# State-space tables computed by VectorE alone, left factors as four products, and matmuls that alternate tiles of TensorE

**Trace summary.** One profiled execution on the slowest core, in us unless ns is written; L12 is line 12 of the kernel. 1 busy time (PEld: TensorE's weight loads), 2 busy tenths in 40 slices (PEclk: granted clock), 3 DMA queues, 4 the chain that ended last, 5 costly groups with the idle time before them and its releaser, 6 DMA issues. The chain is left out here.

```text
span 694.9 us, 10344 instructions
## 1 busy us (share of the span) xinstructions
PE 495.8 (71%) x3828; PEld 464.2 (67%) x3828; DVE 484.8 (70%) x1259; ACT 283.2 (41%) x506; POOL 182.0 (26%) x211
## 2 busy tenths in 40 slices
PE   0004053138888989899895357949999999997895
PEld 0004043137878888888785356949999999997895
DVE  7999987286696696786678567516655555557776
ACT  1040221256477677768667143103444444331110
POOL 5769800100000000000000767700000000027773
PEclk9999999977999999999997567979999999999898
DMA  7900202472510120110000232272466665234443
GB/s 268 400 0 2 46 3 55 107 117 75 120 24 1 24 23 1 24 21 3 1 1 0 76 129 92 98 172 58 102 154 150 151 155 138 58 85 131 144 130 114
DMA packets 43013, 60.00 MB, mean 86 GB/s; under 512 B 11864, under 2 KB 37209, under 8 KB 42584
## 3 DMA queue, kind: packets, MB, share of 16 engines
q1 hardware_dynamic: 34728, 43.72, 22.3%
q0 software_dynamic: 7808, 15.67, 9.5%
q10 hardware_dynamic: 432, 0.02, 0.0%
HBM read 32.19 MB, written 27.26 MB: 86 GB/s over the span
## 5 line engine op out<-in xcount | busy, mean ns | idle before, releaser
L392 PE MATMUL psK<-pw_re,l_re 64*32 64x64 f32 x512 | 25.2, 311 | 95.1 <-DVEq L344 95.1
L392 PEld LDWEIGHTS psK<-pw_re,l_re 64*32 64x32 f32 x512 | 22.5, 149 | 95.6 <-DVEq L344 95.6
L1423 ACT ACTIVATE silu_g<-psGU 128x384 f32<-128x384 f32 (+1 forms) x64 | 33.9, 531 | 118.1 <-PE psGU L1493 118.1
L1138 POOL DMA_INDIRECT expert_rows<-ring,slot_in x48 | 52.2, 1088 | 93.2 <-DVEq L708 75.9
L1286 POOL DMA_INDIRECT ring<-expert_out,slot_out x24 | 25.1, 1047 | 173.4 <-DMA expert_out<-y_out 166.4
L1306 DVE TENSOR_TENSOR act_a<-silu_g,psGU 128x384 f32<-128x384 f32 (+1 forms) x64 | 38.5, 601 | 38.0 <-ACT silu_g L1423 37.8
L1491 PE MATMUL psGU<-job_x_hi,sh_w 128*128 128x384 f32 x128 | 47.8, 374 | 20.7 <-DVE act_a L1306 12.8
L612 POOL DMA_DIRECT2D H<-in_ln_bias x8 | 10.4, 1302 | 169.4 <-ACT xn L779 169.4
L797 ACT ACTIVATE g<-psF,b 128x384 f32<-128x384 f32 x64 | 37.6, 588 | 37.9 <-PE psF L916 37.8
L914 PE MATMUL psG<-sh_w,w 128*128 128x384 f32 x128 | 45.1, 352 | 10.8 <-DVE sh_w L632 10.7
L914 PE MATMUL psF<-h_hi,w 128*128 128x384 f32 x128 | 46.5, 364 | 4.8 <-DVE h_lo L663 3.1
(11 more groups left out here) (240 smaller groups left out, 1622.7 us busy)
## 6 DMA issues: line engine op xcount, KB each, us to landing
expert_rows<-H SPq DMA_DIRECT2D x10, 768.0 KB, 18.6
xin<-expert_rows SPq DMA_DIRECT2D x8, 960.0 KB, 11.4
expert_out<-y_out SPq DMA_DIRECT2D x16, 480.0 KB, 4.0
raw<-in_ex_w SPq DMA_DIRECT2D x8, 768.0 KB, 7.5
H<-in_ln_bias POOLq DMA_DIRECT2D x8, 384.0 KB, 7.5
out<-H SPq DMA_DIRECT2D x8, 384.0 KB, 2.8
raw<-in_raw_w SPq DMA_DIRECT2D x1, 2304.0 KB, 11.4
ssm_kernel<-k_out SPq DMA_DIRECT2D x16, 128.0 KB, 2.1
```

Source lines behind the costliest of these rows:

```text
L392: pe.matmul(out, l_re[r, h].rearrange("p c a -> p (c a)"), pw_re[r, h, 0:NB], start=True, stop=False)
L1138: G.indirect_dma_start(out=xs[:, :], out_offset=bass.IndirectOffsetOnAxis(ap=slot_in[:, k, b * TB + t:b * TB + t + 1], axis=0), in_=z_stag ...
L1423: A.activation(silu_g[par][:, 0:w], psGU[:, 2 * par, 0:w], ACT.Silu).then_inc(silu_ready, 1)
```

**Old kernel.**

| what | value |
|---|---|
| time, median of 3 | 695.76 us (695.24 to 695.91) |
| the profiled execution: time, span | 696.65 us, 694.9 us |
| busy share of the span: PE, DVE, ACT, POOL | 71%, 70%, 41%, 26% |
| the last `psK` matmul starts at | 122.5 us |
| K and `txt` loads of row 0 are issued from | 126.64 us |
| granted TensorE clock, mean of the span | 0.938 |

**Computes.**

```python
dt = exp(log_dt)                                  # (256,)
A = -exp(inv_A_real) + 1j * A_imag                # (256, 64)
dtA = A * dt[:, None]
dA = (1 + dtA / 2) / (1 - dtA / 2)
C_term = C * B[None]                              # (8, 256, 64), C is the input x
V = exp(log(dA)[:, :, None] * arange(256))        # powers of dA
h = 2 * einsum('chn,hnl->chl', C_term, V).real    # (8, 256, 256)
h = concatenate([h, txt], axis=1)                 # (8, 384, 256)
h = h + attn(layernorm(h))                        # retention, feed-forward, two layernorms
h = h + moe(layernorm(h))                         # 8 experts, top 2, and a shared one
```

**Modification.** The host layout and the mathematics stay. GpSimd no longer takes part in the tables, but for two memsets of the zeroth powers. VectorE makes z to z^8 in arrays that hold a power's 128 features side by side, squares z^8 three times to z^64, and multiplies B by it three times (`be`, 4 powers). The work then goes by 4 groups of 32 features per half. For each, VectorE makes the three levels of right factors and the left factors as four separate products of C with the parts of B·z^(64a) (`l4`, 1024 elements per partition each), which TensorE sums in PSUM by four matmuls instead of two; in the last group the four are added to two on VectorE. Successive matmuls go to 8 different tiles of TensorE: row half, then column group. Loads are cut into quarters, as the halves of the partitions hold other features, and are issued by two queues; `txt` is loaded into `H` during the state-space stage, and the K tiles of one batch row by one load each, all issued one after the other. In the diff removed lines are left out, as they stand in the kernel above.

```diff
--- before.py
+++ after.py
@@ -27,11 +27,9 @@
 HP = S_SSM // 2
 HC = 16
 NCHUNK = HP // HC
...
+GH = 32
+GROUPS = HP // GH
 LEVELS = (8, 16, 32)
...
+        pw_re = sb("pw_re", [P, HP, NB])
+        pw_im = sb("pw_im", [P, HP, NB])
+        w_re = sb("w_re", [P, 3, HP])
+        w_im = sb("w_im", [P, 3, HP])
+        be_re = sb("be_re", [P, NA, HP])
+        be_im = sb("be_im", [P, NA, HP])
+        zt_re = sb("zt_re", [P, 8, HP])
+        zt_im = sb("zt_im", [P, 8, HP])
+        g_re = sb("g_re", [P, HP, NA])
+        gn_re = sb("gn_re", [P, HP, NA])
+        gn_im = sb("gn_im", [P, HP, NA])
+        l4 = [sb(f"l4_{j}", [P, 2, GH, B, NA]) for j in range(4)]
+        tv = [sb(f"tv{j}", [P, HP * 4]) for j in range(4)]
+        sq8_re = sb("sq8_re", [P, HP, 4])
+        sq8_im = sb("sq8_im", [P, HP, 4])
+        sq_re = sb("sq_re", [P, GH * NB // 4])
+        sq_im = sb("sq_im", [P, GH * NB // 4])
...
+        V, A = nc.vector, nc.scalar
+        def group(g):
+            return slice(g * GH, (g + 1) * GH)
+        def channel(k, j):
+            return (k // (NCHUNK // 2)) * P + j * 64 + (k % (NCHUNK // 2)) * HC
+        def quarters(sp, tile, src, done):
+            for j in range(2):
+                for half in range(2):
+                    sp.dma_start(tile[64 * j:64 * j + 64, ..., 64 * half:64 * half + 64],
+                                 src[64 * half:64 * half + 64, 64 * j:64 * j + 64]).then_inc(done, 16)
...
         @block.sync
         def _(sp):
...
+            for j in range(2):
+                sp.dma_start(dt_bc[64 * j:64 * j + 64, :].rearrange("p (f h) -> p f h", f=2),
+                             io["log_dt"].rearrange("o (f j h) -> j o f h", f=2, j=2)[j].to_broadcast([64, 2, 64]))\
+                    .then_inc(dt_loaded, 16)
+            quarters(sp, a_im, io["a_im"], im_loaded)
+            quarters(sp, be_im[:, 0, :], io["b_ri"][1], b_loaded)
+            for j in range(2):
+                for half in range(2):
+                    sp.dma_start(c_in[64 * j:64 * j + 64, :, 64 * half:64 * half + 64, :].rearrange("p r h c -> p r (h c)"),
+                                 io["c_ri"][64 * half:64 * half + 64, :, 64 * j:64 * j + 64, :].rearrange("p r h c -> p r (h c)"))\
+                        .then_inc(c_loaded, 16)
             sp.dma_start(raw[:], io["raw_w"]).then_inc(raw_loaded, 16)
             sp.wait_ge(zero_made, 1)
@@ -210,64 +149,61 @@
             w = xs_flat.shape[1] // ZERO_PARTS
             for j in range(ZERO_PARTS):
                 sp.dma_start(xs_flat[:, j * w:(j + 1) * w], zero).then_inc(zeroed, 16)
+            sp.wait_ge(zeroed, 16 * ZERO_PARTS)
+            sp.dma_start(H[:].rearrange("p (b t) d -> p b t d", t=TB)[:, :, TB - 1, :], io["txt"].rearrange("b s d -> s b d"))\
+                .then_inc(txt_loaded, 16)
             for k in range(NCHUNK):
                 sp.wait_ge(evac, 2 * (k + 1))
...
+                for j in range(2):
+                    h0 = channel(k, j)
                     dst = scratch[h0:h0 + HC].rearrange("(g j) c (a b) -> (j c a) g b", j=4, b=NB)
...
+                    sp.dma_start(dst, k_out[:, k % 2, j, :].rearrange("p (g b) -> p g b", b=NB)).then_inc(stored[k % 2], 16)
             for q in range(2):
                 sp.wait_ge(stored[q], 16 * NCHUNK)
             sp.wait_ge(raw_loaded, 16)
...
+            sp.wait_ge(txt_loaded, 16)
...
         @block.scalar
         def _(act):
+            quarters(act, inv_a, io["inv_a"], inv_loaded)
+            quarters(act, be_re[:, 0, :], io["b_ri"][0], b_loaded)
+            act.wait_ge(dt_loaded, 32)
+            A.activation(dt_bc[:], dt_bc[:], ACT.Exp).then_inc(exps, 1)
+            act.wait_ge(inv_loaded, 64)
+            A.activation(inv_a[:], inv_a[:], ACT.Exp).then_inc(exps, 1)
+            act.wait_ge(eighth, 1)
+            for x, z in ((pw_re, zt_re), (pw_im, zt_im)):
+                A.activation(x[:, :, 1:9], z[:].rearrange("p k h -> p h k"), ACT.Copy).then_inc(low_made, 1)
+            for z, sq in ((zt_re, sq8_re), (zt_im, sq8_im)):
+                A.activation(sq[:], z[:, 4:8, :].rearrange("p k h -> p h k"), ACT.Square).then_inc(squared8, 1)
+            act.wait_ge(b_powers, 1)
+            for out, x, s in ((g_re, be_re, 2.0), (gn_im, be_im, -2.0), (gn_re, be_re, -2.0)):
+                A.activation(out[:], x[:].rearrange("p a h -> p h a"), ACT.Copy, scale=s).then_inc(g_made, 1)
+            def squares(s):
+                g, w = divmod(s, 2)
+                w = LEVELS[1 + w]
+                act.wait_ge(level, 2 * (2 * g + 1 + s % 2))
+                for x, sq in ((pw_re, sq_re), (pw_im, sq_im)):
+                    A.activation(sq[:, 0:GH * w // 2].rearrange("p (h k) -> p h k", h=GH), x[:, group(g), w // 2 + 1:w + 1],
+                                 ACT.Square).then_inc(squared, 1)
             def evacuate(k):
+                for j in range(2):
+                    act.wait_ge(summed, 2 * (k + 1))
                     if k >= 2:
                         act.wait_ge(stored[k % 2], 32 * (k // 2))
+                    A.activation(k_out[:, k % 2, j, :], psK[:, j, k % 4, 0:HC * NB // 4], ACT.Copy).then_inc(evac, 1)
+            for g in range(GROUPS):
+                squares(2 * g)
+                squares(2 * g + 1)
+                if g:
+                    evacuate(2 * g - 2)
+                    evacuate(2 * g - 1)
+            evacuate(NCHUNK - 2)
+            evacuate(NCHUNK - 1)
...
         @block.vector
         def _(dve):
@@ -275,18 +211,32 @@
             def link(ins):
                 n[0] += 1
...
+                return ins.then_inc(dve_c, 1)
+            def wait(back=0):
+                dve.wait_ge(dve_c, n[0] - back)
+            def multiply(t, ore, oim, are, aim, bre, bim):
+                link(V.tensor_tensor(t[0], are, bre, ALU.mult))
+                link(V.tensor_tensor(t[1], aim, bim, ALU.mult))
+                link(V.tensor_tensor(t[2], are, bim, ALU.mult))
+                link(V.tensor_tensor(t[3], aim, bre, ALU.mult))
+                wait(2)
+                link(V.tensor_tensor(ore, t[0], t[1], ALU.subtract))
+                wait(1)
+                link(V.tensor_tensor(oim, t[2], t[3], ALU.add))
+            def square(t, ore, oim, are, aim):
+                link(V.tensor_tensor(t[0], are, are, ALU.mult))
+                link(V.tensor_tensor(t[1], aim, aim, ALU.mult))
+                link(V.scalar_tensor_tensor(out=oim, in0=are, scalar=2.0, in1=aim, op0=ALU.mult, op1=ALU.mult))
+                wait(1)
+                link(V.tensor_tensor(ore, t[0], t[1], ALU.subtract))
             dve.wait_ge(exps, 2)
...
+            dve.wait_ge(im_loaded, 64)
             link(V.scalar_tensor_tensor(out=u[:], in0=inv_a[:], scalar=-0.5, in1=dt_bc[:], op0=ALU.mult, op1=ALU.mult))
             link(V.scalar_tensor_tensor(out=v[:], in0=a_im[:], scalar=0.5, in1=dt_bc[:], op0=ALU.mult, op1=ALU.mult))
@@ -304,96 +254,128 @@
             wait()
             link(V.reciprocal(s4[:], s4[:]))
             wait()
...
+            link(V.tensor_tensor(zt_re[:, 0, :], s1[:], s4[:], ALU.mult))
+            link(V.scalar_tensor_tensor(out=zt_im[:, 0, :], in0=v[:], scalar=2.0, in1=s4[:], op0=ALU.mult, op1=ALU.mult))
             wait()
...
+            square([x[:, 0:HP] for x in tv], zt_re[:, 1, :], zt_im[:, 1, :], zt_re[:, 0, :], zt_im[:, 0, :])
+            for k in (2, 4):
+                t = [x[:, 0:HP * k].rearrange("p (k h) -> p k h", k=k) for x in tv]
+                top = [x[:, k - 1:k, :].to_broadcast([P, k, HP]) for x in (zt_re, zt_im)]
+                wait()
+                multiply(t, zt_re[:, k:2 * k, :], zt_im[:, k:2 * k, :], zt_re[:, 0:k, :], zt_im[:, 0:k, :], *top)
+            wait()
+            dve.sem_inc(eighth, 1)
+            t = [x[:, 0:HP] for x in tv]
+            square(t, w_re[:, 0, :], w_im[:, 0, :], zt_re[:, 7, :], zt_im[:, 7, :])
+            wait()
+            square(t, w_re[:, 1, :], w_im[:, 1, :], w_re[:, 0, :], w_im[:, 0, :])
+            wait()
+            square(t, w_re[:, 2, :], w_im[:, 2, :], w_re[:, 1, :], w_im[:, 1, :])
+            dve.wait_ge(b_loaded, 128)
+            for a in range(1, NA):
+                wait()
+                multiply(t, be_re[:, a, :], be_im[:, a, :], be_re[:, a - 1, :], be_im[:, a - 1, :], w_re[:, 2, :], w_im[:, 2, :])
+            wait()
+            dve.sem_inc(b_powers, 1)
+            dve.wait_ge(low_made, 2)
+            def right_level(g, i, parts):
+                w, h = LEVELS[i], group(g)
+                half, even = slice(w // 2 + 1, w + 1), slice(w + 2, 2 * w + 1 if w < NB // 2 else 2 * w, 2)
+                below, odd = slice(w, 2 * w - 1, 2), slice(w + 1, 2 * w, 2)
+                ne = w // 2 if w < NB // 2 else w // 2 - 1
+                half = slice(half.start, half.start + ne)
+                if i == 0:
+                    dve.wait_ge(squared8, 2)
+                    sq = [x[:, h, 0:ne] for x in (sq8_re, sq8_im)]
+                else:
```

(200 more changed lines are left out.)

47 lines of the change are left out of this document (removed).

**Predicted.** VectorE was taken to bound the kernel until 117 us; 31 us off its path plus 1.5 from the tail made about 32 us, so 664 us was predicted, range 657 to 673.

**Effect.** The edit saved 4.4% of the run time.

The changed kernel takes 665.62 us (median of 4, 664.81 to 666.50) against 695.84 us: a ratio of 0.9562, 95% interval 0.9541 to 0.9583, 30.2 us less. The profiled executions have spans of 663.1 and 694.9 us.

What follows compares the result with a forecast made beforehand.

Steps and rivals of the forecast that it cites:

- VectorE's pace without GpSimd: State-space tables: without GpSimd, VectorE needs about 1 ns an element and 0.07 us an operation, ending near 86 us instead of 117.
- The groups: VectorE's tables in four groups of 32 features: about 15 us each, 63 us with the two last additions.
- The setup: VectorE's work before the groups (z, eight powers, z^64, powers of B): ends near 23 us.
- TensorE: the step that failed: State-space matmuls, 128 a chunk instead of 64: at 50 ns each, two chunks need 13 us, inside VectorE's 15.
- the danger: Alternating tiles doubles a matmul to 100 ns: 26 us a group, TensorE ends near 131 us, 704 us total; slower given 0.04.
- The tail: From VectorE's end to the first statistics: shrinks from 13.5 to about 12 us, with `txt` already there.

**Why the prediction was right, and where its steps missed.**

**Main cause.** The kernel went from 695.84 to 665.62 us because VectorE, on which the attention stage waits, finished the state-space tables 29.8 us earlier, at 87.4 us instead of 117.2. Two things made that. GpSimd no longer works beside it: with 52 GpSimd multiplications that nothing reads put beside the new tables, VectorE ended 41.7 us later and the kernel took 707.85 us. And the new form costs VectorE less: when in the kernel before VectorE made the tables of all eight chunks itself, without GpSimd, it ended at 110.4 us (688.66 us in all), and the new form takes it from there to 87.4.

**The sum by parts.** Taking GpSimd out of the old chunks freed VectorE of 27 us of stretching and gave it 20.7 us more work, net 6.8 us. The tables of the new form start 2.3 us earlier than in that kernel without GpSimd's chunks (25.6 instead of 27.8 us), and take 61.9 us instead of 82.6. Elements are nearly the same (46,848 per partition against 48,896), operations are 138 instead of 296. At 0.07 us an operation and 1.04 ns an element that is 11 and 2 us, an estimate from durations in these traces; the remaining 7.5 us would be waits between dependent operations, by subtraction, which no run shows on their own. 6.8 + 2.3 + 20.7 is the 29.8 us.

**VectorE's pace without GpSimd.** The prediction took 0.07 us an operation and about 1 ns an element, 63 us for the four groups, and VectorE done near 86 us. The groups took 61.9 us, and the end was 87.4 us. That step was right. As the reason it named GpSimd's stretching of VectorE's operations alone; by the parts above that is 6.8 of the 29.8 us once VectorE makes the two chunks too, and most of the gain is the new form, which its sum holds without saying so. The Trainium skill's GPSIMD Engine Reference, section Key points, says that GpSimd shares its SBUF interfaces with VectorE and contends with VectorE instructions that have two SBUF inputs; the 0.42 us of a 256-element operation alone and 1.25 us beside GpSimd agree.

**The setup.** VectorE's work ahead of the four groups was put at 23 us, without a row for it, and ended at 25.2. VectorE started at 7.77 us instead of 4.81: the loads are cut into quarters, ScalarE's queue issues eight of them until 5.90 us, and only then come its table load and the two exponentials that VectorE waits for. This term was mis-sized by 2 us.

**TensorE: the step that failed.** The prediction held that TensorE has room for twice the matmuls: at the 50 ns each of the kernel before, two chunks would take 13 us, inside VectorE's 15. It took that rate from an order that sends two matmuls after each other to one tile, and it named alternating tiles as the danger that might double it to 100 ns (TensorE's end near 131 us, though its own terms, a first group ready at 38 us, three groups of 25.6 and a last one of 12.8, give 128). Both were off. With alternating tiles 64 matmuls take 2.04 us, 32 ns each, but a pause of about 2 us follows, so a group takes 15.5 us and not 13, more than VectorE's 14.8. That VectorE still never waited for TensorE is partly luck: the faster bursts, which the prediction did not have, paid for most of the pauses. And the danger lay on the other side. With the row half outermost and the four matmuls that sum into one output in a row on one tile, one took 108 ns, TensorE needed 28 us a group, VectorE waited 22.8 us for it, and the kernel took 701.00 us, all of the gain lost. With two in a row, in the last group of that kernel, it was 45 ns. So four unsummed products are affordable only because they don't follow each other on one tile. The Trainium skill's page TensorE: Matmul & The Clock Gate, section Part 3: Packing small matmuls, says that weight loads overlap with matmuls in flight only when the row group differs. The order that alternates the row halves is the fastest here, as that would have it, but 45 and 108 ns were both measured within one row half, so the difference between those two has another cause than the row group, and it stays open.

**Unsummed products.** They were not priced on their own. With the sums made by VectorE in every group, it ended 7.55 us later and the kernel took 675.06 us, so they are worth 7.55 us on VectorE and about 9 us in all. They are part of what the new form gained.

**The tail.** From VectorE's end to the first statistics 12 us were forecast instead of 13.5, and it stayed at 13.4. The way from TensorE's end to the statistics, with the store and the loads, did get shorter (7.1 us instead of 7.9), but TensorE's end came 6.3 us after VectorE's instead of 5.6. The window from VectorE's end to TensorE's (length, then busy us and records of PE, PEld, DVE, ACT, POOL, then granted clock, DMA share, GB/s):

```profile
87.42:93.71 6.29, 2.91 (x163) 2.42 (x163) 0.00 (x1) 0.66 (x2) 0.00 (x0) 0.50 0.35 79
```

TensorE is busy for 2.9 us of it and stands idle for 3.4, in the pauses that follow its bursts; in the kernel before it was busy for all of its 5.6 us. The setup missed by 2.2 us and the tail by 1.4, the groups gained 1.1; this is why the stage came 29.9 us earlier and not 32.

**What to carry to other kernels.**

Work that is handed to GpSimd beside a bounding VectorE has a price on VectorE: compare durations of one form with and without GpSimd beside it, as the busy share hides the difference (98% with 59 operations or with 147 in the same 60 us). Sums can move from VectorE into PSUM accumulation where TensorE has room, but the order decides whether it has: here a small matmul took 108 ns with four in a row on one tile, 45 to 50 with two, and 32 when each went to another tile, row half first. Which of the two alternations counts, row halves or column groups, no run separated. When a step of a forecast rests on a rate, look which order of tiles that rate was measured with, and whether it holds for longer than a burst.

**What the runs showed of the hardware.**

**GpSimd and VectorE take turns.** Beside GpSimd multiplications of 512 elements (1.2 us each), VectorE's operations of 128, 256 and 1024 elements grew from 0.28 to 1.12, from 0.42 to 1.25 and from 1.22 to 2.06 us: 0.84 us each, whatever the size. 59 operations of VectorE and 50 of GpSimd went through the same 60 us, and 52 GpSimd operations cost VectorE 41.7 us, 0.80 us each. So for the same elements many small operations lose more than few large ones. That the two engines alternate is read from these counts.

**TensorE's pauses.** In the changed kernel 64 matmuls, 256 instructions with their weight loads, run in 2 us of every 4, and the pause ends with nothing that the trace shows. In each period one microsecond (63 to 64, 67 to 68) shows 16 GB/s, which is 16 KB, on otherwise quiet DMA engines, and the instruction queue's packets are of that size (13 packets, 0.21 MB from 38 to 95 us). That the supply of instructions sets the pace is argued from this, and no run tested it. The pauses were there at a granted clock of 1.00 too, with half the matmuls, and they were absent where a matmul took 108 ns, so that 256 instructions lasted 6.9 us. The longest, 4.2 us from 41.7 us, fell beside the load of `txt` (DMA share 0.84, 1.05 and 0.43 in the microseconds from 41 to 44). The Trainium skill's page Runtime: NRT & Kernel Launch, section Instruction fetch mechanics, says that instructions come in blocks of 16 KiB, 256 instructions, with the cost mostly hidden. The size agrees; if the pauses are that cost, 2 us of every 4 were not hidden here.

**A lower clock that cost nothing here.** In the changed kernel the granted clock fell from 1.00 to 0.50 (2.4 to 1.2 GHz) near 45 us, while TensorE stood idle from 41.7 to 45.9 us, and was still 0.57 on average from 120 to 140 us. The small matmuls went at the same pace at both levels: a microsecond within a burst shows 95 and 97 records at 1.00 (39 to 41 us) and 96 and 95 at 0.50 (58.6 to 59.6, 66.3 to 67.3 us). The way from the first statistics to the first feed-forward matmul took 30.1 us at 0.50, and 30.0 before, at 0.78 on average:

```profile
100.81:130.90 30.09, 10.35 (x37) 8.33 (x37) 19.80 (x74) 13.44 (x20) 2.85 (x2) 0.50 0.37 84
```

```profile
130.71:160.70 29.99, 9.69 (x36) 7.77 (x36) 19.71 (x74) 13.26 (x19) 2.85 (x2) 0.78 0.58 118
```

And of the four executions of the kernel with the left factors summed in all groups, two had a mean clock of 0.94 and 0.95 (673.59 and 675.66 us) and two of 0.88 (674.99 and 675.13 us).
